# Order of the two score products within a slot of TensorE's program, in a windowed-attention layer

### Which function is being tuned?

```python
xn = layernorm(x)
qkv = xn @ Wqkv.T + bqkv                     # q, k, v: 16 heads of 16
scores = einsum('bhid,bhjd->bhij', q, k) / sqrt(16)
mask = (j <= i) & (j >= i - 63)
probs = softmax(where(mask, scores, -inf))
attn = einsum('bhij,bhjd->bhid', probs, v) @ Wo.T + bo
h = silu(xn @ wg.T) * (xn @ wu.T)            # wg, wu, wd: integers / 127
x = x + attn + h @ wd.T
```

### What does the change do?

In each slot the call of `scores_by_key` moves ahead of `scores_by_query`, and with it ahead of the waits on the copies of queries and keys that stand in slot 3. The matmuls and the semaphores they raise are the same, as are the programs of the other engines.

```diff
@@ -686,6 +686,10 @@
                     ahead = slot_ahead(c, b, k)
                     if u == 0:
                         pe.wait_ge(s_mrow, t + 1)
+                    if not (is_last(c) and k > 5):
+                        scores_by_key(t, j, b, u)
+                    if is_last(c) and k in (5, 6):
+                        scores_by_key(t, j, b, u + 1)
                     if ahead is not None:
                         if k == NQ - 1:
                             pe.wait_ge(s_qaug, QA * (c + 2))
@@ -693,10 +697,6 @@
                             if is_first(c - 1):
                                 pe.wait_ge(s_open, 16)
                         scores_by_query(*ahead)
-                    if not (is_last(c) and k > 5):
-                        scores_by_key(t, j, b, u)
-                    if is_last(c) and k in (5, 6):
-                        scores_by_key(t, j, b, u + 1)
                     if is_first(c) and k == 4:
                         add_rests()
                     fillers(c, b, k, exact)
```

### Where does the old version spend its time?

The page is one execution under the profiler, slowest core; times in us unless marked ns, Lnnn a source line. Parts: engine busy times, 40 slices in busy tenths (PEclk is TensorE's granted clock), DMA queues, the critical chain, the costliest instruction groups (busy, mean ns, idle before and its releaser), DMA issues.

```text
span 476.4 us, 16883 instructions
## 1 busy us (share of the span) xinstructions
PE 441.3 (93%) x6271; PEld 408.3 (86%) x6271; DVE 373.9 (78%) x1667; ACT 334.2 (70%) x744; POOL 286.9 (60%) x434
## 2 busy tenths in 40 slices
PE   3578799999999999999999999999999999999986
PEld 2568698989899898989889898989989898989885
DVE  2556768888797978888797978878796978878974
ACT  4645967676867767677867767677877767676653
POOL 4615546675865757574865757584765757684520
PEclk9888979999999999999999999999999999999999
DMA  7925005233332525142332525142242525133001
GB/s 234 290 80 151 21 29 150 53 110 85 93 110 65 152 69 151 51 130 68 97 102 68 152 69 150 48 124 75 85 113 69 151 70 147 53 87 90 25 1 47
DMA packets 49347, 46.62 MB, mean 98 GB/s; under 512 B 4856, under 2 KB 48892, under 8 KB 49260
## 3 DMA queue, kind: packets, MB, share of 16 engines
q1 hardware_dynamic: 49264, 45.52, 33.7%
HBM read 8.54 MB, written 4.19 MB: 27 GB/s over the span
## 4 chain that ended last, share of the span: by engine, by line
PE 55%; DVE 21%; ACT 10%; issue 10%; DMA 2%; SPq 1%; ACTq 0%; DVEq 0%
PE ps_d L422 37%; DVE raw_i L1001 5%; PE ps_s L556 4%; PE ps_t L572 4%; DVE tanh_g L1016 4%; PE ps_t L576 3%; DVE y L1035 3%; DVE h_f L1020 3%; ACT raw_i L829 2%; DMA raw_i<-in_L_ffn_w_up 2%; DVE p_lo L1010 2%; DVE stats L945 2%; ACT tanh_g L841 2%; ACT qk_f L800 2%; PE ps_y L595 1%
## 5 line engine op out<-in xcount | busy, mean ns | idle before, releaser
L422 PE MATMUL ps_d<-xT_hi,w_hi 128*128 128x256 f32 x512 | 143.3, 302 | 9.8 <-ACT xT_hi L787 4.7
L1001 DVE CUSTOM_DVE_ANT_0 raw_i<-ps_s,mask_rows 128x128 bf16<-128x128 f32 x512 | 117.0, 283 | 24.4 <-PE ps_s L556 24.3
L422 PE MATMUL ps_d<-xT_lo,w_hi 128*128 128x256 f32 x512 | 133.6, 285 | 0.0
L829 ACT ACTIVATE raw_i<-ps_t 128x512 f32<-128x512 f32 x128 | 76.9, 601 | 57.9 <-PE ps_t L576 57.9
L422 PEld LDWEIGHTS ps_d<-xT_hi,w_hi 128*128 128x128 f32 x512 | 98.8, 193 | 13.9 <-DVE h_f L1020 7.0
L422 PEld LDWEIGHTS ps_d<-xT_lo,w_hi 128*128 128x128 f32 x512 | 98.9, 193 | 0.0
L835 ACT ACTIVATE p_hi<-raw_i 128x512 bf16<-128x512 f32 x128 | 80.8, 631 | 5.1 <-PE ps_y L597 1.1
L1169 POOL TENSOR_TENSOR h_lo<-h_f,h_hi 128x256 fp32r<-128x256 f32 x96 | 77.0, 807 | 10.9 <-ACT h_hi L846 10.6
L1010 DVE TENSOR_TENSOR p_lo<-raw_i,p_hi 128x512 bf16<-128x512 f32 x97 | 73.6, 759 | 7.1 <-ACT p_hi L835 6.9
L572 PE MATMUL ps_t<-max_rows,mask_sel 112*128 112x128 bf16 x512 | 75.4, 223 | 0.1
L576 PE MATMUL ps_t<-q_aug,k_aug 97*128 97x64 bf16 x1024 | 74.9, 193 | 0.0
(11 more groups left out here) (131 smaller groups left out, 1132.3 us busy)
## 6 DMA issues: line engine op xcount, KB each, us to landing
k_aug<-k_parts SPq DMA_DIRECT2D x96, 160.0 KB, 2.8
q_aug<-q_parts SPq DMA_DIRECT2D x96, 128.0 KB, 2.5
x_in<-in_L_attn_x SPq DMA_DIRECT2D x16, 256.0 KB, 2.7
out_rows_dram<-out_rows SPq DMA_DIRECT2D x15, 256.0 KB, 2.1
v_win<-v_win SPq DMA_DIRECT2D x16, 136.0 KB, 2.6
v_win<-v_win SPq DMA_DIRECT2D x32, 68.0 KB, 2.1
raw_qkv<-in_L_attn_Wqkv SPq DMA_DIRECT2D x1, 768.0 KB, 5.6
raw_i<-in_L_ffn_w_gate SPq DMA_DIRECT2D x1, 768.0 KB, 8.6
```

The source lines that it names most:

```text
L422: mm = pe.matmul(dst, a, m, start=first and n == 0, stop=last and n == len(pairs) - 1, skip_group_check=True)
L829: act.activation(p_f[:, u % 2], ps_t[u % 2][:], ACT.Exp).then_inc(s_exp, 1)
L1001: ins = dve.tensor_tensor_reduce(masked[:, u % 2, i], ps_s[u % 2][:, i * P:(i + 1) * P], mask_rows[:], -1.0, -2.0 * NEG, ALU.add, ALU.min, ...
```

### How long did it take before?

| | before |
|---|---|
| median of 3 runs | 480.67 us (478.94 to 481.64) |
| profiled execution | 478.18 us, span 476.4 us |
| granted TensorE clock, mean | 0.981 of full speed |
| TensorE matmul (PE) busy | 441.3 us, 93% |
| VectorE (DVE) busy | 373.9 us, 78% |
| ScalarE (ACT) busy | 334.2 us, 70% |
| GpSimd (POOL) busy | 286.9 us, 60% |

### What happened to the run time?

The edit cost 1.8% of the run time.

The changed kernel takes 488.89 us in the median of 10 runs (486.55 to 490.33); the kernel before, run beside it, 479.96 us (477.92 to 481.96). The ratio is 1.0181 with a 95% interval of 1.0154 to 1.0208: slower by about 8.7 us. This lies 0.4 us above the top of the range.

What follows compares the result with a forecast made beforehand. The prediction took TensorE to bound the steady part and summed over its gaps: 0.42 us later less 0.10 us slack, so 0.32 to 0.42 us a chunk, 4.5 to 5.9 us over 14. It expected 485.5 us, range 482.0 to 488.5.

Steps and rivals of the forecast that it cites:

- the top of the range: Whole kernel: the upper end of the predicted time, 488.5 us.
- the direction: Whole kernel: slower by over 0.5%, chance 0.77; within 0.5% 0.16, faster 0.07.
- the chain: Slots 6 to 7: later scores by query delay maxima, h_f, h_hi, tanh, next h_f, p_lo, weighted values; 0.32 to 0.42 us.
- TensorE is the bound: Steady part: about 26.3 us of matmuls in a chunk of 27, idle time in a few short gaps.
- the 0.24 us gap ended with p_lo: TensorE before slot 7's weighted values: 0.24 us idle read as a wait for the p_lo ending at 262.18.
- the scores by query come 0.42 us later: Each slot on TensorE: scores by query delayed by the length of the scores by key, 0.42 us.
- slack between h_f and h_hi: Slot 6: h_f ends at 259.88, ScalarE takes it at 259.98, so only 0.10 us of lateness is absorbed.
- p_lo was carried along at its old length of 0.70 us: VectorE before slot 7's weighted values: p_lo taken to slide with its chain, 0.32 to 0.42 us, with no GpSimd term.
- The prediction's term: Slot 6's loss: 0.32 to 0.42 us of new TensorE idle time a chunk, 4.5 to 5.9 us over 14 chunks.
- the earlier scores by key bring nothing: All slots: scores by key come 0.41 us earlier, but this gain lies off the path, even where ScalarE waited.

### Why the prediction had the direction and the chain right and the size too small

**The cause, measured.** Slot 6 alone makes the whole loss, and in each steady chunk it is made of two parts: about 0.38 us of lateness that comes down a chain of VectorE and ScalarE, and 0.28 us by which VectorE's p_lo is held up by GpSimd. With slot 6 put back and the other seven slots left in the new order, the kernel took 477.38 us (0.9974 of before); with slot 6 alone in the new order it took 488.66 us (1.0205); the changed kernel takes 488.89 us (1.0181). In slot 6 VectorE has nothing to do until the scores by query are there. Behind their maxima in its program stands h_f, the first hidden block of the next chunk; ScalarE's h_hi, the high part of that block, waits for it; ScalarE's next tanh comes behind h_hi, and behind that tanh the next h_f and p_lo of VectorE, the low part of the exponentials. TensorE's weighted values of slot 7 need this p_lo. With the hidden block moved ahead of the maxima, in the changed kernel, the time was 477.3 us (0.9962). With GpSimd's h_lo, the low part of the hidden block, made to wait for this p_lo and nothing else changed, it was 483.07 us (1.0088).

**That TensorE is the bound, and the loss new idle time in it: right.** The 12 steady chunks grew from 322.80 to 330.50 us, at the full granted clock in both; TensorE's gap ahead of the weighted values of slot 7 grew from 0.24 to 0.90 us in each chunk, and 12 x 0.66 = 7.9 us, close to the 7.7 us by which the stretch grew.

**That the 0.24 us gap ended with p_lo: right.** p_lo ended 0.10 us before TensorE went on (262.18, 262.28), after the change 0.11 us (268.78, 268.89). The profile names "issue" in the one trace and "ACT p_hi" in the other; that p_hi had been done for 2.9 us. When a GpSimd operation was kept off p_lo, which got 0.28 us shorter, the gap got 0.28 us shorter too.

**That the scores by query come 0.42 us later, 0.10 us of it is lost as slack between h_f and h_hi, and 0.32 to 0.42 us come through: the range right, its two terms a little off.** The scores by query came 0.49 us later (the scores by key took 0.57 us from their first start to that of the scores by query, and started 0.08 us earlier). h_f came 0.48 us later and h_hi 0.42, so the slack took 0.06 us. p_lo started 0.43 us later, and the gap without the collision was 0.62 us, 0.38 more than before.

**The step that failed: p_lo was carried along at its old length of 0.70 us.** The prediction slid VectorE's chain by about 0.4 us and did not look at what GpSimd does at the time to which it slid. In GpSimd's program h_lo stands behind the split of the maxima, which starts behind other work of GpSimd and did not move: 260.51 before, 266.43 - 5.91 = 260.52 after, and h_lo 261.60 in both. (5.91 us is what lay between the two traces at the dense work of slot 6.) Before, p_lo started 0.12 us ahead of h_lo, and h_lo paid, 1.18 us where it takes 0.73 to 0.75 alone. After, h_lo starts 0.31 us ahead, takes 0.73 us, and p_lo pays: 0.96 us where it takes 0.68 to 0.70. h_lo has slack: in the kernel in which it waits for p_lo it started about 1.1 us later still, and nothing was lost by it. p_lo has none, so the same collision that was free costs 0.26 to 0.28 us in each chunk. With h_lo made to wait for p_lo the changed kernel took 1.0088 of before in place of 1.0181, about 4.5 us less, so about half of the loss of 1.8% is GpSimd in front of p_lo, 3.6 us of it in the 13 steady chunks.

The means on the two pages point to it: p_lo's from 759 to 814 ns, +5.4 us in all, h_lo's from 807 to 750 ns, -5.5 us. That the two sums are nearly equal is chance. Of the 5.4 us, 13 x 0.26 = 3.4 us is the p_lo of slot 7; 0.7 us is the first chunk, and most of the rest a p_lo early in each chunk that went from 1.03 to 1.14 us behind another h_lo, with no gap of TensorE at the weighted values that use it. And GpSimd got nothing back: its k_parts now runs into p_lo, 1.62 us in place of 1.15, +5.5 us in all.

The prediction's term was 14 x 0.32 to 0.42 = 4.5 to 5.9 us, and its forecast of 485.5 us lay 4.8 us above the kernel before, inside that. With the collision, and over the 13 chunks in which the traces show the gap, it is 13 x 0.66 = 8.6 us; about 8.7 us were measured. That these two agree so closely is in part luck, as the first chunk lost 0.8 us more and the other seven slots gave back about 1.2 us (both below). 8.6 + 0.8 - 1.2 = 8.2 us agrees with 8.7 within the interval, which is 1.3 us to either side.

The Trainium skill, in "SBUF — State Buffer", section "SBUF: two separate sides", says that VectorE and GpSimd share one pair of ports to this memory as an exclusive lock: a VectorE operation with two inputs there, or a GpSimd operation that reads there, holds it for the whole instruction, whichever starts first, and the other is blocked. The traces agree in who pays: in each of the encounters shown here the later starter was the long one and the earlier one kept its usual length. They agree nearly in how much: p_lo, which takes 0.68 us alone, ended 0.54 us behind the recorded end of h_lo (268.78 and 268.24), where a wait until that end would have made it 0.68. Before, h_lo ended 0.60 us behind p_lo at 0.73 us alone; after, k_parts ended 1.03 us behind p_lo at 1.15 us alone.

**That the earlier scores by key bring nothing: nearly right.** ScalarE waited 17 us less for them, and the seven other slots alone in the new order moved the time to 0.9974 of before (0.9951 to 0.9997), a gain of about 1.2 us, at most some 2.4. Two gaps of TensorE in the last chunk are part of it: 0.71 us ahead of the output product and 0.51 us ahead of weighted values before, 0.24 and 0.35 us with the seven slots in the new order, but 0.70 and 0.51 us with slot 6 alone in it. That makes 0.6 us; where the rest arises the runs do not show.

**The first chunk.** There too the p_lo of slot 7 met GpSimd: it started at 74.09, 0.10 us behind a k_parts of 1.17 us, and took 1.62 us, where it had taken 0.96 us before. The lines before, then after:

```profile
72.64 0.96 DVE L1010 TENSOR_TENSOR p_lo<-raw_i,p_hi 128x512 bf16<-128x512 f32 x1
```

```profile
74.09 1.62 DVE L1010 TENSOR_TENSOR p_lo<-raw_i,p_hi 128x512 bf16<-128x512 f32 x1
...
75.81 0.18 PE L595 MATMUL ps_y<-v_win,p_hi 128*128 128x34 bf16 x1 [0.61 <-issue]
```

The weighted values of slot 7 came 2.79 us behind those of slot 6 before and 3.58 us after (72.23 to 75.81), and 2.80 us with h_lo, and with it the k_parts that stands behind it in GpSimd's program, made to wait for p_lo. So this chunk lost 0.8 us, all of it to the collision.

### What carries over to other kernels?

Swapping two calls in one engine's program moves one result earlier and one later; price it slot by slot, by which other engine sat idle for the later one and by what stands behind it in that engine's program, since that, and not the result itself, may be what is urgent. When a chain slides by a few tenths of a microsecond, look at what the neighbouring engine does at the new time: here it decided whether VectorE or GpSimd started first, and so who paid for the overlap. And if a wait names an engine that had long been done, take the other semaphore of that wait.

### What did the runs show of the hardware?

- VectorE's subtraction of 128x512 into bfloat16 takes 0.68 to 0.70 us alone, 0.96 us when it started 0.31 us behind a GpSimd subtraction of 0.73 us, and 1.62 us when it started 0.10 us behind one of 1.17 us.
- GpSimd's subtraction of 128x256 takes 0.73 to 0.75 us alone and 1.18 us when it started 0.12 us behind VectorE's; its subtraction of 128x512 takes 1.15 to 1.17 us alone and 1.62 us when it started 0.37 us behind VectorE's.
- In these encounters the cost fell on the later starter alone. A shift of VectorE's start by 0.43 us took 0.45 us off GpSimd's h_lo, which had slack, and put 0.26 us on VectorE's p_lo, which had none, and 0.47 us on GpSimd's k_parts.
